# One run of Gram strips a block, unit transposes behind the layer work, the last layers spread out, and an eighth gather slot, in a DLRM interaction tower

## The chip, the cores and the metric

The kernel runs on one core of one Trainium2 chip. The metric is the device time of the launch in microseconds (us), the median of three runs. A profiled execution of the same program has its own time beside its span.

## The reference

The batch has 2048 samples. Each sample looks up 26 embedding rows of 128 floats, one per table, and has one dense row. All pairs among the 27 vectors are multiplied (a Gram matrix, of which the 351 entries above the diagonal are kept), the dense row is appended, and three layers follow:

```python
e = jnp.stack([tbl_0[ids[:, 0]], ..., tbl_25[ids[:, 25]]], axis=1)
all_emb = jnp.concatenate([bottom_output[:, None, :], embeddings], axis=1)
gram = jnp.einsum('bfd,bgd->bfg', all_emb, all_emb)
h = jnp.concatenate([z, r_bottom_output], axis=1)
h = jnp.maximum(h @ W_top1 + b_top1, 0.0)   # 479 -> 512
h = jnp.maximum(h @ W_top2 + b_top2, 0.0)   # 512 -> 256
y = h @ W_top3
```

## The kernel before, in words

The batch is 16 tiles of 128 samples; a tile is four blocks of 32 samples; two tiles are a pair (`GROUPS` is 8). Every engine walks through the 64 blocks with its own hand-written program, and semaphores alone tie them together; no scheduler moves anything.

An embedding gets to the chip in one of two ways. Sixteen tables (20 in the first and the fifth pair) are **gathered** by POOL: a *unit* is four indirect DMAs of 128 rows into one of the `RING` slots of `X`, and POOL starts unit n when TensorE's semaphore `xt_full` says that unit n - RING + 1 (counted from one) has been transposed. The 68 units are one per block, and four extra ones for the tiles that have 20 gathered tables (one a tile). TensorE **transposes** a unit (`transposes`, L329, four instructions) into one PSUM bank, and ScalarE copies it into `XT` (`move_xt`, L471 and L475).

The ten smallest tables (six in the first and fifth pair) are **looked up** on TensorE: VectorE writes one-hot columns (`one_hot`, L496), and TensorE multiplies a table part by them (`lookups`, L366). A pair's lookups are 180 products (100 for six tables); they are done during the blocks of the pair before, 22 or 23 a block, or 12 or 13. ScalarE places the result in `XT` (`place_hot`, L604).

**Gram strips** (`gram`, L346): each sample's 27x26 products, 32 samples a block. The profile shows two passes, each a weight load and a matmul, for a sample: 128 instructions a block. After the four blocks of a tile VectorE transposes the result (`z_transpose`, L504) and folds it, TensorE transposes it again (`z_transposes`, L385), and the **layers** follow: `layer1` (L404 and L407, four column chunks a pair), ScalarE's `relu` (L625), `layer2` (L419), VectorE's `layer3` (L535). In the text, M is a block's portion of layer 1 or layer 2: there is one in six of the eight blocks of a pair, from the third tile on.

In `step(b)` of TensorE a block's lookups and its strips are cut into two runs (`RUNS = 2`), and the transposes of the next block's unit stand between:

```python
lookup_run(b, 0)
for n in UNITS_OF.get(b + 1, [])[-1:]:
    transposes(n)
gram(b, 0)
for run in range(1, RUNS):
    lookup_run(b, run)
    gram(b, run)
mlp(b // BLOCKS, b % BLOCKS)
```

So the strips of block b use a unit transposed one block earlier.

## Time and profile before

| | |
|---|---|
| median of 3 runs | 545.93 us (545.55 to 548.54) |
| profiled execution | 541.64 us, span 538.8 us |
| TensorE matmul busy | 409.3 us, 76% of the span |
| TensorE weight load busy | 351.0 us, 65% |
| POOL busy | 266.6 us, 49% |
| VectorE busy | 257.0 us, 48% |
| ScalarE busy | 116.9 us, 22% |
| mean granted TensorE clock | 0.895 of full speed |

What lies outside the span is 2.8 us. The first 52.7 us fill the pipeline, the seven pairs of tiles that still do lookups take until 497.7 us, and the last two tiles and the end of the layers take the rest. Busy shares are averages over these stages.

### The profile page before, as it was taken

The page shows a single profiled execution, that of the slowest core. Times are in us where ns is not written, and L with a number is a line of the kernel's source. Part 1 is how long each engine was busy: PE and PEld are TensorE (multiplying, and loading weights), DVE is VectorE, ACT ScalarE, POOL GpSimd, SP SyncE. Part 2 cuts the span into 40 slices and gives each one's busy share as a digit, 9 for nine tenths or more (in the row PEclk, how much of TensorE's full clock was granted, in tenths as well). Part 3 has the DMA queues.
Part 4 walks back from the last instruction along what each step waited for, and adds up shares of the span by engine and source line. Part 5 has one row for each costly group of instructions (what it writes and reads, how often), then busy time and mean ns, then how long its engine had stood idle before and what let it go on. Part 6 is the DMA issues. An engine that isn't in the chain of part 4 may idle for free.

```text
span 538.8 us, 14045 instructions
## 1 busy us (share of the span) xinstructions
PE 409.3 (76%) x6112; PEld 351.0 (65%) x6112; DVE 257.0 (48%) x781; ACT 116.9 (22%) x218; POOL 266.6 (49%) x281
## 2 busy tenths in 40 slices
PE   3515875878979878886887686797887987888797
PEld 3505654766767767675676465686775876767686
DVE  6606854564444654455332353455554555442323
ACT  3203432111212222031212022121121222203221
POOL 6774664554525355345556356354552556534100
PEclk9765995889979899899999599698997989989899
DMA  7524463122102021111132121012110211111000
GB/s 211 159 57 105 147 190 129 40 67 65 41 21 69 27 70 38 28 51 35 49 75 64 32 65 44 22 42 69 51 50 26 56 41 42 38 31 36 18 4 1
DMA packets 16684, 32.42 MB, mean 60 GB/s; under 512 B 5488, under 2 KB 8176, under 8 KB 16496
## 3 DMA queue, kind: packets, MB, share of 16 engines
q0 software_dynamic: 8704, 17.84, 13.0%
q1 hardware_dynamic: 7920, 13.69, 8.2%
q8 instruction: 48, 0.79, 0.6%
q14 instruction: 12, 0.10, 0.1%
HBM read 31.50 MB, written 0.01 MB: 58 GB/s over the span
## 4 chain that ended last, share of the span: by engine, by line
PE 54%; another core or an unknown queue 18%; DVE 13%; issue 12%; ACT 2%; DMA 1%; SPq 0%; ACTq 0%; DVEq 0%
PE hot_ps L366 24%; DVE onehot L496 9%; PE gram_ps L346 9%; PE h_ps L407 7%; PE h_ps L419 5%; PE xt_ps L329 4%; PE h_ps L404 3%; DVE tab L545 1%; DVE Z L504 1%; PE zt_ps L385 1%; DMA stage_sb<-in_hot_dram 1%; ACT XT L604 0%; ACT tab L633 0%; DVE h L535 0%
## 5 line engine op out<-in xcount | busy, mean ns | idle before, releaser
L318 POOL DMA_INDIRECT X<-in_table_dram,rows_sb x272 | 265.2, 975 | 233.2 <-PE xt_ps L329 130.2
L496 DVE TENSOR_SCALAR onehot<-ids_wide,row_value 128x256 fp32r<-128x256 int16 x640 | 193.3, 370 | 154.7 <-remote 113.8
L366 PE MATMUL hot_ps<-onehot,tab 128*128 128x256 f32 x1280 | 214.0, 314 | 45.9 <-ACT tab L633 27.2
L366 PEld LDWEIGHTS hot_ps<-onehot,tab 128*128 128x128 f32 x1280 | 182.1, 207 | 58.5 <-issue 33.5
L346 PE MATMUL gram_ps<-XT 128*27 128x26 f32 x4096 | 74.8, 194 | 60.7 <-issue 50.9
L346 PEld LDWEIGHTS gram_ps<-XT 128*27 128x27 f32 x4096 | 54.7, 108 | 89.6 <-issue 77.2
L475 ACT COPY XT<-xt_ps 128x512 f32<-128x512 f32 x64 | 38.8, 607 | 250.3 <-PE xt_ps L329 178.8
L604 ACT COPY XT<-hot_ps 128x256 f32<-128x256 f32 x72 | 49.4, 686 | 67.9 <-remote 43.6
L329 PE MATMUL xt_ps<-ident,X 128*128 128x128 f32 x272 | 45.6, 282 | 10.0 <-issue 5.6
L407 PE MATMUL h_ps<-stage_sb,w_sb 128*128 128x256 f32 (+3 forms) x198 | 50.8, 397 | 0.0
L419 PE MATMUL h_ps<-w_sb,stage_sb 128*128 128x256 f32 x128 | 37.7, 444 | 10.0 <-issue 8.1
L407 PEld LDWEIGHTS h_ps<-stage_sb,w_sb 128*128 128x128 f32 (+1 forms) x198 | 40.0, 212 | 6.3
L329 PEld LDWEIGHTS xt_ps<-ident,X 128*128 128x128 f32 x272 | 33.1, 145 | 13.4 <-issue 12.1
L419 PEld LDWEIGHTS h_ps<-w_sb,stage_sb 128*128 128x128 f32 x128 | 26.3, 216 | 15.1 <-issue 9.1
L504 DVE STREAM_TRANSPOSE Z<-gram_ps 128x832 f32<-128x832 f32 x16 | 16.8, 1050 | 34.1 <-remote 30.4
L526 DVE COPY stage_sb<-zt_ps 128x384 f32<-128x384 f32 x16 | 8.9, 558 | 45.9 <-remote 39.4
L625 ACT ACTIVATE stage_sb<-h_ps,b_sb 128x256 f32<-128x256 f32 (+1 forms) x33 | 13.4, 455 | 80.0 <-remote 56.5
L545 DVE TENSOR_TENSOR tab<-stage_sb,tab 128x512 fp32r<-128x512 f32 (+1 forms) x25 | 15.3, 637 | 22.6 <-ACT tab L633 19.0
L404 PE MATMUL h_ps<-bottomT,w_sb 128*128 128x256 f32 (+1 forms) x66 | 23.6, 443 | 0.1
L535 DVE TENSOR_TENSOR h<-h_ps,vec_sb 128x256 f32<-128x256 f32 x16 | 6.7, 416 | 18.0 <-PE h_ps L419 13.4
L633 ACT CAST tab<-stage_sb 128x512 fp32r<-128x512 f32 (+1 forms) x25 | 13.4, 593 | 5.8 <-DMA stage_sb<-in_hot_dram 5.7
L404 PEld LDWEIGHTS h_ps<-bottomT,w_sb 128*128 128x128 f32 x66 | 11.0, 207 | 1.1 <-ACT stage_sb L625 0.2
(32 smaller groups left out, 59.7 us busy)
## 6 DMA issues: line engine op xcount, KB each, us to landing
ids_wide<-in_hot_ids_dram SPq DMA_DIRECT2D x14, 320.0 KB
X<-in_table_dram,rows_sb POOLq DMA_INDIRECT x272
stage_sb<-in_hot_dram SPq DMA_DIRECT2D x15, 256.0 KB
stage_sb<-in_hot_dram SPq DMA_DIRECT2D x10, 192.0 KB
bottomT<-in_bottom_t_dram SPq DMA_DIRECT2D x8, 128.0 KB
w_sb<-in_w_dram SPq DMA_DIRECT2D x1, 1024.0 KB
w_sb<-in_w_dram SPq DMA_DIRECT2D x1, 512.0 KB
vec_sb<-in_vecs_dram SPq DMA_DIRECT2D x1, 256.0 KB
```

The source lines that it names most:

```text
L318: pool.indirect_dma_start(X[:, n % RING, k, :], None, table, bass.IndirectOffsetOnAxis(idx[:, column:column + 1], 0)).then_inc(gathered[n ...
L329: mm = pe.transpose(xt_ps[:, P * k:P * (k + 1)], X[:, n % RING, k, :], ident[:])
L346: mm = pe.matmul(gram_ps[PAD * q:PAD * q + SLOTS, group // GROUPS_PER_BANK, at:at + NG], sample, sample[:, 1:SLOTS], start=True, stop=True)
L366: mm = pe.matmul(hot_ps[i % 2][:, 0:WIDE], tab[u][:, part, D * c:D * (c + 1)], onehot[p % ONEHOTS][:, c - PIECE[u][h], :], start=(c == 0 a ...
L404: pe.matmul(h1_bank(g, c), w1_sb[:, len(CHUNKS), P * c:P * (c + 1)], bottomT[:, bottom:bottom + count, :], start=True, stop=False)
L407: mm = pe.matmul(h1_bank(g, c), w1_sb[0:k, j, P * c:P * (c + 1)], ZT[g % 2][0:k, j, 0:count, :], start=False, stop=(j == len(CHUNKS) - 1))
L419: mm = pe.matmul(h2_ps[:, 0:N2], h1T[:, c, P * (t % 2):P * (t % 2 + 1)], w2_sb[:, c, :], start=(c == 0), stop=(c == C1 - 1))
L475: copy(XT[:, t % XTILES, PAD * j:PAD * (j + 1), 0:ALWAYS].rearrange("d s (k f) -> d s k f", f=FOUR), xt_ps[:].rearrange("d (k s f) -> d s ...
L496: compared = dve.tensor_scalar(onehot[p % ONEHOTS][:, c - PIECE[u][h], :], ids_wide[:, u, :], row_value[:, c:c + 1], None, ALU.is_equal)
L504: dve.transpose(Z[:].rearrange("p g (b m) -> p g b m", b=2), gram_ps[:, :, 0:NG * GROUPS_PER_BANK].rearrange("p b (m g) -> p g b m", g=NG) ...
L545: dve.tensor_tensor(tab[u][:, 1, at], stage[q % STAGES][:, 0:at.stop - at.start], tab[u][:, 0, at], ALU.subtract).then_inc(part1, 1)
L604: act.copy(XT[:, at:at + 2, :, hot_slot(u)], hot_ps[i % 2][:, 0:WIDE].rearrange("d (t s) -> d t s", t=2)).then_inc(hot_placed, 1)
```

## The change: what it does

On TensorE a block now does all its lookups, then all 32 strips in one run, then an extra unit's transposes if there is one, then M, and last the transposes of the next block's unit. The two runs are gone.

The last two tiles have a step of their own (`last_step`): layer 1 of tiles 12 and 13 is done in two blocks, two chunks in each; layer 1 of tile 14 in the first two blocks of tile 15 and its layer 2 in the third; and after the last strips the four products of layer 1 with the dense row of tile 15 stand ahead of the transposes that they do not need (`bottoms_last`).

`RING` is 8, so POOL fills eight slots at the start and each later unit waits for a transpose one unit earlier; for the room in SBUF `dynamic_dma_scratch_size` is 2048 for 4096. VectorE does `layer3` after the first freed one-hot piece of a block instead of after all, ScalarE moves the next unit at the end of its step, and the splitting of the four late tables is spread over six steps for four.

```diff
-RING = 7
+RING = 8
-RUNS = 2
+SPLIT_STEPS = 6
...
             def step(b):
-                for n in UNITS_OF.get(b + 1, [])[:-1]:
-                    transposes(n)
-                lookup_run(b, 0)
-                for n in UNITS_OF.get(b + 1, [])[-1:]:
-                    transposes(n)
-                gram(b, 0)
-                for run in range(1, RUNS):
-                    lookup_run(b, run)
-                    gram(b, run)
+                lookups(*slice_of(b))
+                gram(b)
+                for n in UNITS_OF[b + 1][:-1]:
+                    transposes(n)
                 mlp(b // BLOCKS, b % BLOCKS)
+                transposes(UNITS_OF[b + 1][-1])
+
+            def last_step(b):
+                t, j = b // BLOCKS, b % BLOCKS
+                if t == TILES - 2:
+                    gram(b)
+                    if j == 0:
+                        z_transposes(t - 1)
+                    if j < 2:
+                        layer1(len(JOBS) - 3, 2 * j)
+                        layer1(len(JOBS) - 3, 2 * j + 1)
+                    else:
+                        layer2(t - 4 + j)
+                if t == TILES - 1:
+                    if j == 0:
+                        z_transposes(t - 1)
+                    if j < 2:
+                        layer1(len(JOBS) - 2, 2 * j)
+                        layer1(len(JOBS) - 2, 2 * j + 1)
+                    if j == 2:
+                        layer2(t - 1)
+                    gram(b)
+                if b < TILES * BLOCKS - 1:
+                    transposes(UNITS_OF[b + 1][0])
...
             for u in range(HOT_BASE):
                 lookups(0, PRODUCTS[0][u], PRODUCTS[0][u + 1])
-                if u >= 3 and u - 3 in UNITS_OF[0]:
-                    transposes(u - 3)
+                if u == 2:
+                    transposes(UNITS_OF[0][0])
+                if u == 4:
+                    transposes(UNITS_OF[0][1])
...
+            bottoms_last()
             z_transposes(TILES - 1)
-            layer2(TILES - 2)
             for c in range(C1):
-                layer1(len(JOBS) - 1, c)
+                layer1_last(c)
             layer2(TILES - 1)
...
-    nc = _bacc.Bacc("TRN2", target_bir_lowering=False, num_devices=1, dynamic_dma_scratch_size=4096)
+    nc = _bacc.Bacc("TRN2", target_bir_lowering=False, num_devices=1, dynamic_dma_scratch_size=2048)
```

TensorE's program, in a block of the third tile that has a portion of layer 1; before (L366 lookups, L329 unit transposes, L346 strips, L404 and L407 layer 1):

```order
L366 MATMUL hot_ps<-onehot,tab 128x256 x11
L329 MATMUL xt_ps<-ident,X 128x128 x4
L346 MATMUL gram_ps<-XT 27x26 x16
L366 MATMUL hot_ps<-onehot,tab 128x256 x12
L346 MATMUL gram_ps<-XT 27x26 x16
L404 MATMUL h_ps<-bottomT,w_sb 128x256
L407 MATMUL h_ps<-stage_sb,w_sb 128x256 x3
```

The same place in the changed kernel (L373 lookups, L354 strips, L402 and L405 layer 1, L335 transposes):

```order
L373 MATMUL hot_ps<-onehot,tab 128x256 x23
L354 MATMUL gram_ps<-XT 27x26 x32
L402 MATMUL h_ps<-bottomT,w_sb 128x256
L405 MATMUL h_ps<-stage_sb,w_sb 128x256 x3
L335 MATMUL xt_ps<-ident,X 128x128 x4
```

What moved: the transposes, whose semaphore lets POOL go on, stood ahead of 32 strips, a half of the lookups and M, and now stand behind all of them; the strips of a block, in two runs of 16 with 11 or 12 lookups between, are one run of 32.

The end of TensorE's program, from the last strips on; before (L385 transposes of the folded Gram matrix, L419 layer 2):

```order
L346 MATMUL gram_ps<-XT 27x26 x32
L404 MATMUL h_ps<-bottomT,w_sb 128x128
L407 MATMUL h_ps<-stage_sb,w_sb 128x128 x3
L404 MATMUL h_ps<-bottomT,w_sb 128x128
L407 MATMUL h_ps<-stage_sb,w_sb 128x128 x3
L419 MATMUL h_ps<-w_sb,stage_sb 128x256 x4
L385 MATMUL zt_ps<-ident,folded 128x128 x2
L385 MATMUL zt_ps<-ident,folded 95x128
L419 MATMUL h_ps<-w_sb,stage_sb 128x256 x4
```

The end of the changed kernel (L417 the products of `bottoms_last`, L387 the same transposes, L426 the rest of layer 1, L438 layer 2):

```order
L354 MATMUL gram_ps<-XT 27x26 x32
L417 MATMUL h_ps<-bottomT,w_sb 128x128
L417 MATMUL xt_ps<-bottomT,w_sb 128x128
L417 MATMUL hot_ps<-bottomT,w_sb 128x128 x2
L387 MATMUL zt_ps<-ident,folded 128x128 x2
L387 MATMUL zt_ps<-ident,folded 95x128
L426 MATMUL h_ps<-stage_sb,w_sb 128x128 x3
L426 MATMUL xt_ps<-stage_sb,w_sb 128x128 x3
L426 MATMUL hot_ps<-stage_sb,w_sb 128x128 x6
L438 MATMUL h_ps<-w_sb,stage_sb 128x256 x4
```

What moved: the two layer 2 portions of tiles 13 and 14 and half of layer 1 of tile 14 are gone from behind the last strips to blocks ahead of them, and only the four products with the dense row stand between the strips and the transposes.

## Rows read from the trace of the kernel before

**Rows 1.** Windows: us; PE, PEld, DVE, ACT, POOL busy (count); PEclk, DMA share, GB/s.

```profile
52.70:115.90 63.20, 47.84 (x742) 40.32 (x741) 39.75 (x122) 18.00 (x35) 36.66 (x38) 0.85 0.41 123
178.70:241.90 63.20, 52.03 (x784) 44.48 (x778) 33.06 (x105) 13.18 (x25) 30.79 (x33) 0.95 0.16 43
241.90:302.10 60.20, 42.88 (x704) 35.91 (x702) 22.11 (x67) 11.14 (x22) 35.92 (x39) 0.91 0.22 56
302.10:370.70 68.60, 54.69 (x783) 46.16 (x782) 32.36 (x103) 13.90 (x26) 33.13 (x35) 0.88 0.18 46
497.70:538.80 41.10, 35.11 (x690) 30.31 (x685) 11.30 (x27) 9.14 (x21) 2.34 (x3) 0.96 0.03 8
```

**Rows 2.** Timeline of PE, one block: start, us, line, count, [idle before <-releaser].

```profile
140.90 0.60 PE L329 MATMUL xt_ps<-ident,X 128*128 128x128 f32 x4
141.43 0.42 PE L346 MATMUL gram_ps<-XT 128*27 128x26 f32 x32
141.78 1.69 PE L366 MATMUL hot_ps<-onehot,tab 128*128 128x256 f32 x12
143.39 0.42 PE L346 MATMUL gram_ps<-XT 128*27 128x26 f32 x32
143.74 0.70 PE L404 MATMUL h_ps<-bottomT,w_sb 128*128 128x256 f32 x2
...
145.39 1.71 PE L366 MATMUL hot_ps<-onehot,tab 128*128 128x256 f32 x10
147.78 0.38 PE L366 MATMUL hot_ps<-onehot,tab 128*128 128x256 f32 x1 [0.69 <-issue]
148.00 0.60 PE L329 MATMUL xt_ps<-ident,X 128*128 128x128 f32 x4
```

**Rows 3.** Timeline of POOL: first and last gather of that block.

```profile
142.05 0.95 POOL L318 DMA_INDIRECT X<-in_table_dram,rows_sb  x1 [2.41 <-PE xt_ps L329]
...
145.81 0.94 POOL L318 DMA_INDIRECT X<-in_table_dram,rows_sb  x1 [0.30 <-issue]
```

**Rows 4.** Timeline of DVE, behind the strips that ended at 143.8.

```profile
147.91 1.05 DVE L504 STREAM_TRANSPOSE Z<-gram_ps 128x832 f32<-128x832 f32 x1 [3.54 <-remote]
```

**Rows 5.** Windows two from a burst's start to TensorE's stop, one without gathers, one slow.

```profile
142.05:146.82 4.77, 4.77 (x62) 4.29 (x61) 2.11 (x7) 0.77 (x2) 3.79 (x4) 1.00 0.18 45
149.15:151.28 2.13, 2.13 (x58) 1.90 (x58) 1.84 (x7) 0.75 (x2) 1.82 (x2) 1.00 0.12 31
505.96:535.60 29.64, 29.34 (x540) 25.84 (x541) 7.83 (x18) 7.54 (x18) 0.00 (x0) 1.00 0.01 2
155.16:161.09 5.93, 5.93 (x25) 5.21 (x21) 2.89 (x11) 0.00 (x0) 0.00 (x0) 0.50 0.01 3
```

**Rows 6.** Timeline of PE in the next block, second run of strips and M.

```profile
150.96 0.49 PE L346 MATMUL gram_ps<-XT 128*27 128x26 f32 x15
...
155.16 1.22 PE L404 MATMUL h_ps<-bottomT,w_sb 128*128 128x256 f32 x2
156.17 2.77 PE L407 MATMUL h_ps<-stage_sb,w_sb 128*128 128x256 f32 x6
158.38 2.91 PE L366 MATMUL hot_ps<-onehot,tab 128*128 128x256 f32 x11
```

**Rows 7.** Timeline of PE: the wait for Z ahead of tile 14.

```profile
503.01 0.97 PE L346 MATMUL gram_ps<-XT 128*27 128x26 f32 x64 [2.92 <-DVE Z L504]
```

**Rows 8.** Timelines of POOL and ACT at the start: the 28th gather, and ScalarE's next copy.

```profile
39.03 0.95 POOL L318 DMA_INDIRECT X<-in_table_dram,rows_sb  x1 [0.30 <-issue]
...
43.18 0.66 ACT L604 COPY XT<-hot_ps 128x256 f32<-128x256 f32 x1 [21.02 <-remote]
```

**Rows 9.** Timelines of DVE and PE at the end.

```profile
524.51 1.04 DVE L504 STREAM_TRANSPOSE Z<-gram_ps 128x832 f32<-128x832 f32 x1
...
526.10 0.34 DVE L517 COPY_PREDICATED folded<-fill_mask,Z 128x144 f32<-128x144 int32 x1
...
529.06 0.55 DVE L526 COPY stage_sb<-zt_ps 128x384 f32<-128x384 f32 x1
```

More of the change, by code:

```diff
@@ L40 @@
 GROUPS = TILES // 2
-HOTS = [HOT_BASE, HOT, HOT, HOT, HOT_BASE, HOT, HOT, HOT]
+LAST = 2 * BLOCKS * (GROUPS - 1)
+HOTS = [HOT_BASE if n % (GROUPS // 2) == 0 else HOT for n in range(GROUPS)]
+LATE = HOTS.index(HOT)
 FIRST = [sum(HOTS[:n]) for n in range(GROUPS + 1)]
@@ L280, in _ @@
             load_low_ids(1)
-            for q in range(FIRST_PIECE[HOT_BASE], FIRST_PIECE[HOT_BASE + 1]):
-                load_piece(q)
+            load_late(0)
             load_high_ids(1)
-            for q in range(FIRST_PIECE[HOT_BASE + 1], FIRST_PIECE[HOT]):
-                load_piece(q)
+            for b in range(1, SPLIT_STEPS):
+                load_late(b)
             load_bottom(1)
@@ L330, in transposes, with gram, strips @@
                 mm.then_inc(xt_full, 1)
-            def gram(b, run):
+            def gram(b):
                 t, j = b // BLOCKS, b % BLOCKS
-                if run == 0:
-                    pe.wait_ge(xt_moved, UNITS_OF[b][-1] + 1)
-                    if j == 0:
-                        pe.wait_ge(hot_placed, FIRST[t // 2 + 1])
-                        pe.wait_ge(bottom_placed, t + 1)
-                        wait(pe, z_ready, t)
-                count = PAD // RUNS
-                for pos in range(PAD * j + count * run, PAD * j + count * (run + 1)):
+                pe.wait_ge(xt_moved, UNITS_OF[b][-1] + 1)
+                if j == 0:
+                    pe.wait_ge(hot_placed, FIRST[t // 2 + 1])
+                    pe.wait_ge(bottom_placed, t + 1)
+                    wait(pe, z_ready, t)
+                strips(t, j)
+            def strips(t, j):
+                for pos in range(PAD * j, PAD * (j + 1)):
                     group, q = pos // 4, pos % 4
@@ L372, in lookups @@
                         mm.then_inc(piece_used, 1)
-            def lookup_run(b, run):
-                n, low, high = slice_of(b, run, run + 1)
-                lookups(n, low, high)
             def z_transposes(t):
@@ L408, in layer1, with bottoms_last, layer1_last @@
                                    ZT[g % 2][0:k, j, 0:count, :], start=False, stop=(j == len(CHUNKS) - 1))
+                mm.then_inc(h1_full, 1)
+            def bottoms_last():
+                g = len(JOBS) - 1
+                wait_bottom(pe, TILES - 1)
+                pe.wait_ge(h1_moved, C1 * g)
+                pe.wait_ge(xt_moved, len(UNITS))
+                pe.wait_ge(hot_placed, len(LOOKUPS))
+                for c in range(C1):
+                    pe.matmul(h1_bank(g, c), w1_sb[:, len(CHUNKS), P * c:P * (c + 1)],
+                              bottomT[:, (TILES - 1) % BOTTOMS, :], start=True, stop=False)
+            def layer1_last(c):
+                g = len(JOBS) - 1
+                if c == 0:
+                    pe.wait_ge(zt_moved, TILES)
+                for j, k in enumerate(CHUNKS):
+                    mm = pe.matmul(h1_bank(g, c), w1_sb[0:k, j, P * c:P * (c + 1)],
+                                   ZT[g % 2][0:k, j, 0, :], start=False, stop=(j == len(CHUNKS) - 1))
                 mm.then_inc(h1_full, 1)
@@ L551, in step @@
                     z_transpose(t - 1)
-                if j == 2 and t > 0:
+                if j == 2 and 0 < t < TILES - 2:
                     move_zt(t - 1)
-                for p in pieces_ended(b):
+                freed = pieces_ended(b)
+                for p in freed[:1]:
+                    one_hot(p + ONEHOTS)
+                if 3 <= t < TILES - 2 and t % 2 == 1 and j == 3:
+                    layer3(t - 3)
+                for p in freed[1:]:
                     one_hot(p + ONEHOTS)
@@ L593, in _ @@
         def _(act):
-            def moves(b):
-                for n in UNITS_OF.get(b, []):
-                    move_xt(act, nc.scalar.copy, n)
             def place_hot(i):
@@ L652, in step @@
                     place_bottom(t + 1)
-                if b < SOMETIMES:
-                    u = HOT_BASE + b
-                    for q in range(FIRST_PIECE[u], FIRST_PIECE[u + 1]):
-                        split_first(q)
-                if t == TILES - 1 and j >= 2:
-                    relu(len(JOBS) - 2, 2 * (j - 2))
-                    relu(len(JOBS) - 2, 2 * (j - 2) + 1)
+                for q in LATE_PIECES[PER_STEP * b:PER_STEP * (b + 1)]:
+                    split_first(q)
+                for n in UNITS_OF.get(b + 1, []):
+                    move_xt(act, nc.scalar.copy, n)
             for u in range(HOT_BASE):
@@ L665, in _ @@
                     place_hot(u - 1)
-                if u >= 4 and u - 4 in UNITS_OF[0]:
-                    move_xt(act, nc.scalar.copy, u - 4)
+                if u == 3:
+                    move_xt(act, nc.scalar.copy, UNITS_OF[0][0])
+                if u == 5:
+                    move_xt(act, nc.scalar.copy, UNITS_OF[0][1])
             place_hot(HOT_BASE - 1)
```

70 lines of the change are left out of this document (38 added, 32 removed).

## The prediction

> **What bounds the kernel now.** I read the busy shares first, then cut the span by pairs of tiles, then read one block on TensorE and POOL side by side. The seven pairs that do lookups take 497.7 - 52.7 = 445.0 us, 63.6 us each on the mean [rows 1]. TensorE is the busiest engine, but a block is not set by its work alone. In the block of [rows 2] its own work, start to start, is 0.53 (transposes) + 0.35 + 1.61 (12 lookups) + 0.35 (strips, twice) + 1.65 (layer 1) and 1.41 (11 lookups, from twelve in 1.61) = 5.90 us, and the block takes 148.00 - 140.90 = 7.10. The difference is a stop just ahead of the last lookup, booked as "issue".
>
> POOL explains that stop. The transposes end at 141.50; the four gathers start at 142.05 and end at 145.81 + 0.94 = 146.75, so a burst of gathers is 4.70 us long and begins 0.55 after the transposes [rows 3]. Two things happen on TensorE during a burst. First, its semaphores come late: the strips end at 143.8, but VectorE, which waits for them, starts at 147.91, 1.16 us behind the burst's end [rows 4]. Second, TensorE runs out of instructions. From the burst's start to the stop it ran 62 + 61 = 123 instructions in one block and 58 + 58 = 116 in the next, though the time was 4.77 us in one and 2.13 in the other [rows 5]. I read eight more such stretches, with 104 to 121. So it is a number of instructions, not a time: some 118 after POOL begins, then a trickle until about 1.3 us after POOL ends. At the end of the kernel, where POOL does nothing, 1081 run in 29.64 us with TensorE 99% busy [rows 5].
>
> The block of before is thus a loop: 0.55 to the burst, 4.70 burst, 1.25 until the next transposes start (148.00 - 146.75), 0.53 transposes: 7.03 against 7.10 measured. It fits because 64 cheap strip instructions run in the 0.55 us ahead of the burst, and the 118 then cover the 24 of the lookups, the other strips, M (16) and nearly all of the next lookups. Where the first strips come late, for the wait on Z, the 118 end inside the second run: 15 of 32 strip passes are done at 151.3, and the rest and M wait for POOL. M starts at 155.16, which is 1.31 behind the end of that burst (149.15 + 4.70) [rows 6]. That block is the picture of what the change makes everywhere.
>
> **The change part by part.** *The new order in a block.* The transposes end, and 0.55 us later the burst starts; in that time 5 of 23 lookups run. The other 18 are 36 instructions, so 118 - 36 = 82 are left of the 128 of the strips. At 0.134 us a lookup (1.61 for 12) the strips stop about 2.9 us after the burst's start. The trickle over the 2.8 us that remain gives some 20 instructions (in rows 6, seventeen passes, 34 instructions, took 3.6 us and the release), and the last strips and M come behind the burst. M then starts 1.31 after its end as in [rows 6], takes 1.65, and only then come the transposes that let POOL go on. A block with M: 0.55 + 4.70 + 1.31 + 1.65 + 0.53 = 8.74 us, for 7.1. A block without: 7.09.
>
> Per pair with six portions of M, two blocks without, and 0.7 us for the two Z transposes on the path (estimated at the 0.35 of a like run of cheap instructions): 52.4 + 14.2 + 0.7 = 67.3. The first pair has no M: 56.7 + 0.7. Three steps have an extra unit (one in each of the first, fourth and fifth pair); each is another burst, with its release and start 4.70 + 1.3 + 0.55 = 6.6 us. Sum: 64.0 for the first pair, 73.9 for the fourth and fifth, 4 x 67.3 = 269.2 for the other four: 481.0 against 445.0, so **+36.0**. The gains are inside this sum: with the strips behind the burst and nothing waiting on late semaphores, Z is ready during M and the lookups, and layer 3's first step, which now stands earlier in VectorE's block, no longer comes too late for layer 2. I let both waits vanish. Merging the runs also drops about 0.15 us of change-over a block, but that lies in the time TensorE waits for POOL, so it counts nothing; if nothing held TensorE it would be 8 us.
>
> *The clock.* In [rows 6] M took 158.38 - 155.16 = 3.22 us for 1.65: behind the nearly idle stretch the granted clock was 0.50, its level of 1.2 GHz [rows 5], and I found such a fall behind each of five stretches like it. The change puts 2.9 us of near idleness into every block. With M at half clock that is +1.57, and +0.5 for the transposes. Below, zero; above, 36 blocks x 2.1 = 76. Lookups at half clock cost nothing (they run during the burst), and they shorten the idle stretch behind them to about 1 us, so I expect the fall in every second block: 18 x 1.3 = **+23**. The Trainium skill, TensorE: Matmul & The Clock Gate, section "The HAM clock gate", says that the clock falls back after idle time; the trace agrees (0.50 behind the stretch, 1.00 in the windows ahead of it).
>
> *RING = 8.* In steady state POOL waits for each transpose as before, so the slot brings nothing there. At the start POOL issues 32 gathers in one go for 28. ScalarE waited 21.02 us for a TensorE semaphore of work long done, and it came 3.2 us behind the last gather (39.03 + 0.95) [rows 8]. Four more gathers of 1.25 us: **+5.0** (between 0, if another thing let it go, and 5). At the other end the last burst is over one block sooner: 8.74 becomes the 5.90 of work: **-2.8**. The halved DMA scratch: gathers follow each other at 0.30 us, with no sign that POOL waits for room; I cost it at nothing.
>
> *The end.* TensorE is full there, so layers moved between blocks cost and save nothing. The wait of 2.92 us for Z [rows 7] goes. Behind the last strips VectorE needs 526.44 - 524.5 = 1.9 us until the fold is done, of which the four dense products (1.6) cover most; then the copy of Z (0.55 [rows 9]) and its hand-overs, which layer 2 of tile 14 covered before, are bare: 1.5 in all. Net **-1.4**.
>
> *Spread splits, VectorE's layer 3, ScalarE's order:* all lie beside the burst. If that cover went, the move of a unit (0.6 us) would stand ahead of the strips once a block.
>
> Sum against the profiled time: 541.6 + 36.0 + 23 + 5.0 - 2.8 - 1.4 = 601.4 us. The median of the runs shown was 4.3 above the profiled execution; I forecast 603.
>
> **The rivals.** *Faster: the stops are not tied to the number of instructions after POOL begins.* The Trainium skill, Runtime: NRT & Kernel Launch, section "Instruction fetch mechanics", says that fetching code is mostly hidden. By that the shortage has another cause, say the interleaving of strips and lookups itself. What it would do here, from rows: a block costs its 5.90 us of work less 0.15, at least the 6.6 of POOL's own loop; seven pairs with 59 bursts at 6.6 and 2.0 us a pair for other waits give 403, that is -42, but the transposes behind M still hold POOL back by up to 1.65 in 36 blocks, half of which I count: +30. With +5.0, -1.4: 533. It decides if TensorE runs more than about 180 instructions (36 + 128 + 16) behind a burst's start; the counts of 104 to 123 speak against it, the even count is my reading of ten stretches only.
>
> *The same: the trickle is enough.* If 46 strip instructions get through in 2.8 us, M starts with the release, 8.1 a block with M (0.6 less, 36 times), and the clock stays up (the sum without it is 578): 578 - 22 = 556; with the waits gone entirely and no loss at the start, 546.
>
> *Far slower: the halved scratch holds gathers back.* If each gather but the first waited for the one before to land (at least another 1.2 us), bursts get 3.6 longer, 59 times: +212, 815. Nothing in the profile speaks for it.
>
> *The eighth slot does nothing, or the burst at the start does not hold the semaphores:* 598. It is inside the likeliest case.
>
> **How the numbers follow.** Likeliest case, block loop lengthened by M: 0.77, own range 575 to 635 (clock from 0 to somewhat over half its bound). Trickle enough: 0.07, 546 to 560. Faster: 0.14, 520 to 540. Scratch: 0.02. To hold 8 in 10, I leave out the faster case and the scratch, and what lies above 632: 553 to 632. A measurement of this kernel tells 0.5% (2.7 us) from no change. Faster by more than that: 0.14; within (half of the trickle case): 0.04; slower: 0.82.
>
> **What would show it.** In the profile after, the starts of bursts in blocks with M lie 8.7 to 10 us apart; the strips' run is cut once a block, some 2.9 us behind the burst's start, by idle time booked as issue; M starts 1.3 us behind the burst's end; the waits for Z and of layer 2 are gone; at the start POOL issues 32 gathers in a row and ScalarE's long wait ends near 48 us for 43.2; TensorE's mean clock is below 0.895. It is wrong if the strips run uncut during a burst, if bursts lie less than 7.5 us apart, or if single gathers get longer.

## The result and the profile after

| | before | after |
|---|---|---|
| median on one chip, side by side | 548.2 us (544.7 to 552.2, 10 runs) | 625.4 us (622.8 to 627.0, 10 runs) |
| profiled execution; its span | 541.64; 538.8 us | 627.59; 625.9 us |
| mean granted TensorE clock | 0.895 | 0.842 |

The change makes the kernel slower by 14%: the ratio is 1.140, with a 95% interval of 1.136 to 1.144. The forecast was 603 us, slower, between 553 and 632. The sign, the mechanism and the range were right; the number was 22 us low. A ratio compares only executions in the faster of the two groups that a kernel's times sometimes form, so it can differ a little from the quotient of two medians.

The page of the changed kernel (busy us, share of the span, instructions):

```profile
PE 439.3 (70%) x6112; PEld 381.6 (61%) x6112; DVE 260.4 (42%) x781; ACT 117.8 (19%) x218; POOL 269.1 (43%) x281
L324 POOL DMA_INDIRECT X<-in_table_dram,rows_sb x272 | 267.8, 985 | 308.3 <-PE xt_ps L335 233.5
L354 PE MATMUL gram_ps<-XT 128*27 128x26 f32 x4096 | 93.1, 197 | 130.7 <-issue 125.6
```

The counts of instructions are those of before, and GpSimd's gathers take what they took, 0.94 us in the median; two of the 272, at 65.15 and 71.39, took 5.93 and 3.40. TensorE idles 125.6 us ahead of strips with "issue" as the reason, which is to say that it waits for nothing that the profile shows; GpSimd waits 233.5 us for transposes. TensorE's busy time grew by 30 us (409.3 before) although its work is the same, which already says that much of it ran at the lower clock.

One block of the changed kernel on TensorE, beside [rows 2, 6] (start, us, line, count, idle ahead and its releaser):

```profile
145.08 0.80 PE L402 MATMUL h_ps<-bottomT,w_sb 128*128 128x256 f32 x2
145.67 2.77 PE L405 MATMUL h_ps<-stage_sb,w_sb 128*128 128x256 f32 x6
148.23 0.96 PE L335 MATMUL xt_ps<-ident,X 128*128 128x128 f32 x4
148.95 3.00 PE L373 MATMUL hot_ps<-onehot,tab 128*128 128x256 f32 x23
151.87 0.66 PE L354 MATMUL gram_ps<-XT 128*27 128x26 f32 x38
153.01 0.18 PE L354 MATMUL gram_ps<-XT 128*27 128x26 f32 x1 [0.47 <-issue]
153.72 0.25 PE L354 MATMUL gram_ps<-XT 128*27 128x26 f32 x3 [0.53 <-issue]
154.46 0.18 PE L354 MATMUL gram_ps<-XT 128*27 128x26 f32 x1 [0.49 <-issue]
155.17 0.40 PE L354 MATMUL gram_ps<-XT 128*27 128x26 f32 x21 [0.52 <-issue]
155.50 0.97 PE L402 MATMUL h_ps<-bottomT,w_sb 128*128 128x256 f32 x2
156.26 2.77 PE L405 MATMUL h_ps<-stage_sb,w_sb 128*128 128x256 f32 x6
158.82 0.80 PE L335 MATMUL xt_ps<-ident,X 128*128 128x128 f32 x4
```

GpSimd's gathers in the same stretch, beside [rows 3]:

```profile
149.47 0.94 POOL L324 DMA_INDIRECT X<-in_table_dram,rows_sb  x1 [5.72 <-PE xt_ps L335]
...
153.22 0.94 POOL L324 DMA_INDIRECT X<-in_table_dram,rows_sb  x1 [0.30 <-issue]
159.88 0.94 POOL L324 DMA_INDIRECT X<-in_table_dram,rows_sb  x1 [5.72 <-PE xt_ps L335]
```

The burst runs from 149.47 to 154.16. The strips get 38 of their 64 passes, and then one to three every 0.7 us; the other 21 come at 155.17, and M starts at 155.50, 1.34 behind the burst. M runs 3.32 us for 1.65, the transposes follow it, and the next burst starts 10.41 us after this one. Two windows, from a burst's start to the cut and the M behind it, beside [rows 5]:

```profile
149.47:152.40 2.93, 2.93 (x59) 2.76 (x58) 2.57 (x9) 1.06 (x2) 2.32 (x3) 1.00 0.13 29
155.50:158.90 3.40, 3.40 (x17) 2.63 (x10) 1.05 (x1) 0.00 (x0) 0.00 (x0) 0.54 0.02 5
```

59 + 58 = 117 instructions behind the burst's start, as the 123 and 116 of before; then M at a granted clock of 0.54.

The stops don't coincide with the transfers of instructions that the trace records. Its instruction queue q8 moves 48 packets, 0.79 MB, in the whole run, in the kernel before and in the changed one alike; between 149.4 and 155.6, the burst and the cut together, the trace has packets of the gathers' queue alone, and they fill 17% of the DMA engines' time.

**Where the 87.1 us of span lie**, from the ends of the strips in both traces:

| stretch | before | after | difference | forecast |
|---|---|---|---|---|
| start to the end of the first block's strips | 59.4 | 64.3 | +4.9 | +5.0 |
| from there to the end of the seventh pair's strips | 438.3 | 515.5 | +77.2 | +36.0 + 23 |
| from there to the end | 41.1 | 46.1 | +5.0 | -2.8 - 1.4 |

### The profile page after: what moved, and what is told of

Same layout as the page of the kernel before. It is cut to its first block, busy times and chain, and to the rows that moved or that the text cites. A ratio compares the mean times of both kernels' runs of the same rounds, so it can differ in the third digit from the quotient of the medians.

```text
span 625.9 us, 14043 instructions
## 1 busy us (share of the span) xinstructions
PE 439.3 (70%) x6112; PEld 381.6 (61%) x6112; DVE 260.4 (42%) x781; ACT 117.8 (19%) x218; POOL 269.1 (43%) x281
## 4 chain that ended last, share of the span: by engine, by line
PE 68%; issue 23%; another core or an unknown queue 5%; ACT 2%; DVE 1%; DMA 0%; DVEq 0%
PE hot_ps L373 26%; PE gram_ps L354 14%; PE h_ps L405 9%; PE h_ps L438 7%; PE xt_ps L335 6%; PE h_ps L402 4%; PE zt_ps L387 1%; ACT tab L677 1%; ACT XT L514 0%; ACT XT L648 0%; DMA rows_sb<-in_rows_dram 0%; DVE stage_sb L567 0%; PE hot_ps L426 0%; DVE Z L543 0%
## 5 line engine op out<-in xcount | busy, mean ns | idle before, releaser
L324 POOL DMA_INDIRECT X<-in_table_dram,rows_sb x272 | 267.8, 985 | 308.3 <-PE xt_ps L335 233.5
L373 PE MATMUL hot_ps<-onehot,tab 128*128 128x256 f32 x1280 | 186.0, 304 | 41.1 <-issue 23.6
L373 PEld LDWEIGHTS hot_ps<-onehot,tab 128*128 128x128 f32 x1280 | 173.8, 209 | 43.4 <-issue 25.4
L354 PE MATMUL gram_ps<-XT 128*27 128x26 f32 x4096 | 93.1, 197 | 130.7 <-issue 125.6
L354 PEld LDWEIGHTS gram_ps<-XT 128*27 128x27 f32 x4096 | 67.1, 109 | 158.7 <-issue 145.4
L405 PE MATMUL h_ps<-stage_sb,w_sb 128*128 128x256 f32 (+3 forms) x192 | 62.4, 477 | 0.0
L405 PEld LDWEIGHTS h_ps<-stage_sb,w_sb 128*128 128x128 f32 (+1 forms) x192 | 49.4, 266 | 10.9
L335 PE MATMUL xt_ps<-ident,X 128*128 128x128 f32 x272 | 48.4, 307 | 9.1 <-issue 9.1
L335 PEld LDWEIGHTS xt_ps<-ident,X 128*128 128x128 f32 x272 | 37.5, 159 | 15.7 <-issue 10.6
L438 PE MATMUL h_ps<-w_sb,stage_sb 128*128 128x256 f32 x128 | 46.2, 524 | 0.0
L438 PEld LDWEIGHTS h_ps<-w_sb,stage_sb 128*128 128x128 f32 x128 | 33.5, 275 | 7.0
L402 PE MATMUL h_ps<-bottomT,w_sb 128*128 128x256 f32 (+1 forms) x64 | 28.7, 541 | 1.3 <-DVE stage_sb L567 1.3
L402 PEld LDWEIGHTS h_ps<-bottomT,w_sb 128*128 128x128 f32 x64 | 13.1, 253 | 2.7 <-DVE stage_sb L567 1.8
(36 smaller groups left out, 64.3 us busy)
```

The source lines that it names most:

```text
L324: pool.indirect_dma_start(X[:, n % RING, k, :], None, table, bass.IndirectOffsetOnAxis(idx[:, column:column + 1], 0)).then_inc(gathered[n ...
L335: mm = pe.transpose(xt_ps[:, P * k:P * (k + 1)], X[:, n % RING, k, :], ident[:])
L354: mm = pe.matmul(gram_ps[PAD * q:PAD * q + SLOTS, group // GROUPS_PER_BANK, at:at + NG], sample, sample[:, 1:SLOTS], start=True, stop=True)
L373: mm = pe.matmul(hot_ps[i % 2][:, 0:WIDE], tab[u][:, part, D * c:D * (c + 1)], onehot[p % ONEHOTS][:, c - PIECE[u][h], :], start=(c == 0 a ...
L402: pe.matmul(h1_bank(g, c), w1_sb[:, len(CHUNKS), P * c:P * (c + 1)], bottomT[:, bottom:bottom + count, :], start=True, stop=False)
L405: mm = pe.matmul(h1_bank(g, c), w1_sb[0:k, j, P * c:P * (c + 1)], ZT[g % 2][0:k, j, 0:count, :], start=False, stop=(j == len(CHUNKS) - 1))
```

## The experiments

The theory from the prediction is called B here: a burst of gathers leaves TensorE some 118 instructions and then a trickle, so it matters which work stands where between the transposes and the burst. The rival S says that the shortage belongs to how instructions are mixed, whatever GpSimd does.

**One gather in four (e7).** The changed kernel, with one gather a unit; the four transposes all read it, so three quarters of the gathered rows are left out.

```
-                for k in range(FOUR):
+                for k in range(1):
                     column = TILE_COLUMNS * t + ...
```

> The changed kernel, leaving out three of the four gathers of every unit (TensorE transposes the first gather's rows four times), so that POOL's bursts are 1 us for 4.7; TensorE's program is the same. Theory B: no run of strips is cut, semaphores come at once, a block takes TensorE's own 5.8 us or less, the start is 25 us shorter: 430 to 480 us. Rival S (the order on TensorE starves it by itself): strips are cut as before, 590 us or more.

Measured: 359.2 us (one run), granted clock 0.995. B's mechanism holds, and even its number was too timid. The second pair of tiles, window:

```profile
64.20:105.50 41.30, 41.04 (x771) 38.36 (x771) 30.24 (x103) 13.25 (x25) 8.94 (x8) 1.00 0.14 35
```

TensorE does a pair's 771 matmuls in 41.30 us and is busy for 41.04 of them; the changed kernel takes 74 for the same instructions. Nothing is wrong with the new order as TensorE's work; all but 0.3 us of a pair's loss comes with the bursts. This settles S. It does not tell GpSimd's work on a gather from the gather's own transfers, since both shrank to a quarter, and the order of before was not run this way.

**Each edit of the order by itself, in the kernel before (e1, e2).** e1 only puts the strips in one run; the transposes stay between the halves of the lookups.

```
                 for n in UNITS_OF.get(b + 1, [])[-1:]:
                     transposes(n)
+                lookup_run(b, 1)
                 gram(b, 0)
-                for run in range(1, RUNS):
-                    lookup_run(b, run)
-                    gram(b, run)
+                gram(b, 1)
                 mlp(b // BLOCKS, b % BLOCKS)
```

> The kernel before with one part of the change alone: the 32 strips of a block in one run; the transposes stay between the two halves of the lookups (11 lookups, transposes, 12 lookups, 32 strips, M). Theory B (a burst of four gathers begins 0.55 us behind the transposes, TensorE gets some 115 instructions in it and then next to none until 1.3 us behind the burst's end): the 128 strip instructions are cut 1.7 us behind the burst's start, and M and the next 11 lookups stand between the release and the next transposes, so bursts lie 8.5 us (no M) to 12 us (M) apart: 690 to 740 us, slower than the full change. Rival S (the long run of strips is what costs, wherever the transposes stand): as the full change, near 625. Rival P (TensorE's own work bounds): 540.

Measured: 744.4 us, ratio 1.365 (1.357 to 1.372), just above B's range. e2 only moves the block's last unit of transposes behind M, with ScalarE's moves at the end of its step; two runs of strips stay.

```
                 lookup_run(b, 0)
-                for n in UNITS_OF.get(b + 1, [])[-1:]:
-                    transposes(n)
                 gram(b, 0)
...
                 mlp(b // BLOCKS, b % BLOCKS)
+                for n in UNITS_OF.get(b + 1, [])[-1:]:
+                    transposes(n)
```

> The kernel before with the other part alone: the unit's transposes behind M, the strips still in two runs of 16 with lookups between (and ScalarE's move of the unit at the end of its step). Theory B: the second run of strips is cut by the same limit, M starts 1.3 us behind the burst's end and the transposes behind it, so bursts with M between them lie 8.7 to 10.3 us apart as in the full change: 610 to 630 us. Rival S: 545 to 555, since the strips are still in two runs.

Measured: 658.8 us, ratio 1.208 (1.201 to 1.215), far from S and well above B's 610 to 630: a miss in size. Both lose, and each alone loses more than the two together with the rest of the change (1.140). So the edits don't add up. A part of that gap may belong to ring and buffer: with those of before, the changed kernel's ratio is 1.190 (e10, below), close to e2's. In e1 the strips are cut as forecast, and with the transposes early the next burst still has to wait for M and half the lookups:

```profile
141.09 0.88 PE L346 MATMUL gram_ps<-XT 128*27 128x26 f32 x45
...
146.13 0.26 PE L346 MATMUL gram_ps<-XT 128*27 128x26 f32 x5 [1.20 <-issue]
146.33 2.59 PE L366 MATMUL hot_ps<-onehot,tab 128*128 128x256 f32 x11
148.72 1.05 PE L329 MATMUL xt_ps<-ident,X 128*128 128x128 f32 x4
```

There the eleven lookups behind the starved stretch run slowly (2.39 us from start to start, for 1.41 in [rows 2]), ahead of the transposes, where they hold GpSimd back; the changed order has all lookups behind the transposes, beside the burst. That this is why both edits together cost less than e1 alone is argued from such blocks; no run separates it.

**Ring and buffer (e3, e8, e9, e10).** I had costed these at nothing but the start. e3 is the kernel before with both edits and no other.

```
-RING = 7
+RING = 8
-    nc = _bacc.Bacc(..., dynamic_dma_scratch_size=4096)
+    nc = _bacc.Bacc(..., dynamic_dma_scratch_size=2048)
```

> The kernel before with eight slots in the ring and the smaller DMA scratch, nothing else. Theory B: 32 gathers in one go at the start hold TensorE's semaphores 5.0 us longer (the first strips end near 64.3 us for 59.4), and one block at the end is free of a burst: +3 to +5 us, ratio 1.005 to 1.009. Rival: the slot and the scratch are harmless, ratio 0.998 to 1.002; if the scratch held gathers back, single gathers get longer and the time is above 560.

Measured: 725.7 us, ratio 1.328 (1.322 to 1.334). B forecast 1.005 to 1.009: a miss by 180 us. Its single gathers are as long as before (0.94 us, 0.30 apart). What differs is when a burst starts. One block of e3 on TensorE:

```profile
172.32 0.60 PE L329 MATMUL xt_ps<-ident,X 128*128 128x128 f32 x4
172.85 0.42 PE L346 MATMUL gram_ps<-XT 128*27 128x26 f32 x32
173.21 1.70 PE L366 MATMUL hot_ps<-onehot,tab 128*128 128x256 f32 x12
174.83 0.70 PE L346 MATMUL gram_ps<-XT 128*27 128x26 f32 x19
176.00 0.30 PE L346 MATMUL gram_ps<-XT 128*27 128x26 f32 x5 [0.47 <-issue]
177.46 0.25 PE L346 MATMUL gram_ps<-XT 128*27 128x26 f32 x3 [1.16 <-issue]
...
179.15 1.22 PE L404 MATMUL h_ps<-bottomT,w_sb 128*128 128x256 f32 x2
```

GpSimd's timeline in e3, the first gather of the burst in that block and of the next:

```profile
173.20 0.94 POOL L318 DMA_INDIRECT X<-in_table_dram,rows_sb  x1 [8.02 <-PE xt_ps L329]
...
184.80 0.97 POOL L318 DMA_INDIRECT X<-in_table_dram,rows_sb  x1 [6.92 <-PE xt_ps L329]
```

The transposes end at 172.92, and the burst starts 0.28 us later; in [rows 2, 3] it was 0.55. The first run of strips starts 0.35 us ahead of the burst, for 0.62 before. TensorE then gets 12 lookups and 19 strip passes, some 62 instructions (74 with those under way at the burst's start), where it had 116 to 123. The second run of strips is cut in the middle, M waits behind it, and the next burst comes 11.60 us after this one.

So I formed theory E: the strips' 64 instructions of 0.35 us use up what TensorE has at hand, and a burst that starts ahead of their refill leaves it half as much. Four runs tell whether the unit, the buffer or the start does it. e8 is e3 with a ring of seven, so that only the buffer differs from the kernel before.

> The kernel before with seven units in the ring, and only the buffer of GpSimd's descriptors halved from 4096 to 2048. Eight units and 2048 together took the kernel before to 725.7 us, and in its trace a burst of gathers starts 0.26 us behind the semaphore of the transposes instead of 0.54 us. Theory D (the buffer's size sets that start, and the earlier start alone makes the loss): 700 to 730 us, the gathers at +0.26 us. Theory R (the eighth unit does it): 542 to 550 us, the gathers at +0.54 us.

Measured: 693.4 us, ratio 1.290 (1.276 to 1.303). The gathers start 0.28 us behind the transposes' end. The smaller buffer alone makes a loss of this kind, as D says, if somewhat less than its 700 to 730.

e9 has eight units and a buffer of 3072 (eight units with 4096 were not run, so the eighth unit was never measured by itself).

> The kernel before with eight units in the ring and the buffer of GpSimd's descriptors at 3072 instead of 4096. Theory R (the eighth unit does it): 715 to 735 us. Theory D (the buffer's size does): 545 to 555 us if 3072 still starts a burst 0.5 us behind the semaphore of the transposes, the 3 to 5 us being the start's four further gathers.

Measured: 690.3 us, ratio 1.295 (1.283 to 1.307), start at 0.28 us. Of the sizes tried only 4096 starts a burst at 0.55. The time lies nearer R's range than D's, which assumed a later start; e8 shows that the ring isn't needed for the loss.

e11 is e3 with a delay on GpSimd, a memset of one column and a wait for it, ahead of each burst:

```
                 wait(pool, xt_full, n - RING + 1)
+                if n >= RING:
+                    pool.memset(pad[:, 0:1], 0.0).then_inc(padded, 1)
+                    pool.wait_ge(padded, n - RING + 1)
```

> The kernel before with eight units in the ring and the buffer at 2048 (725.7 us), and a small memset of GpSimd with a wait for it behind each wait for the transposes, so that a burst starts 0.3 to 0.4 us later. Theory E (TensorE has so many instructions at hand, the 64 strips behind the transposes use them up in 0.35 us, and a burst that starts ahead of their refill leaves it half as many): the loss goes, 545 to 575 us. Theory R (eight units or the small buffer make the loss by another way, as by colliding transfers): 715 to 740 us.

Measured: 549.6 us (543.1 to 556.2, 4 runs) beside 533.4 of the kernel before on that chip, so 1.03 of it where e3 took 1.33. On the same chip e9, which also has eight units and starts its bursts at 0.28, takes 690.3: an added instruction and an added wait are worth some 140 us. One burst's start on GpSimd in e11:

```profile
149.41 0.10 POOL L319 MEMSET pad<- 128x1 f32 x1 [2.01 <-PE xt_ps L334]
149.78 0.95 POOL L323 DMA_INDIRECT X<-in_table_dram,rows_sb  x1 [0.27 <-POOL pad L319]
```

TensorE in the same block of e11:

```profile
149.28 0.42 PE L351 MATMUL gram_ps<-XT 128*27 128x26 f32 x32
149.63 1.68 PE L371 MATMUL hot_ps<-onehot,tab 128*128 128x256 f32 x12
151.24 0.37 PE L351 MATMUL gram_ps<-XT 128*27 128x26 f32 x24
151.82 0.25 PE L351 MATMUL gram_ps<-XT 128*27 128x26 f32 x4 [0.22 <-issue]
152.57 0.28 PE L351 MATMUL gram_ps<-XT 128*27 128x26 f32 x4 [0.50 <-issue]
153.28 0.38 PE L409 MATMUL h_ps<-bottomT,w_sb 128*128 128x256 f32 x1 [0.43 <-issue]
```

The burst now starts 0.50 us behind the first strip. That 0.2 to 0.3 us in the start of a burst make the loss, in this order of instructions, is shown by e8 and e11. What stands behind it is argued only, also that it is the first run of strips that must be ahead of the burst. E's count fits one way (62 instructions behind the start at 0.35 us, 72 here at 0.50, 116 to 123 at 0.62), but in this block of e11 the run is still cut; it recovers because the trickle is denser (stops of 0.2 to 0.5 us for 0.5 and 1.2) and M begins inside the burst.

e10 asks the same of the changed order: a ring of seven and 4096 in the changed kernel.

> The changed kernel with seven units in the ring and the buffer of GpSimd's descriptors at 4096, so that a burst starts some 0.28 us later again and the start has 28 gathers for 32. Here nothing but layer work stands ahead of the transposes, and the strips wait for ScalarE's move, so the later start hardly changes what TensorE gets behind a burst's start. Theory T (the order of the steps makes the loss): 610 to 640 us. Theory D' (ring and buffer make most of the loss in the changed kernel too, as they do alone in the kernel before): 540 to 580 us.

Measured: 631.5 us (631.0 to 636.5), ratio 1.190 (1.181 to 1.200) on a chip on which the kernel before takes 533.4. D' is out: ring and buffer don't make the changed kernel's loss. By the spans of the two traces (629.0 and 625.9) the start is 5.6 us shorter, the seven pairs 2.8 longer and the end 5.9 longer, and the strips are cut after the same count of instructions whether a burst starts at 0.28 or at 0.55.

These two traces are of different chips, though, and the ratios say more: 1.190 here against 1.140, and above the 1.12 to 1.17 that T's 610 to 640 us make of 546. The smaller buffer may have saved the new order time, since each burst now comes 0.27 us sooner behind the transposes that close the loop; over some fifty bursts that is an estimated 14 us. Or the kernels fare differently on the two chips, as e3 (725.7) and e9 (690.3) do with like starts. The changed kernel wasn't run on this chip, so this stays open.

**The old order in the changed kernel (e12).** All other edits to the work of TensorE and VectorE stay; ring and buffer are those of before, and so is the place of ScalarE's moves in a step. TensorE's step (up to the last eight blocks):

```
             def step(b):
-                lookups(*slice_of(b))
-                gram(b)
-                for n in UNITS_OF[b + 1][:-1]:
-                    transposes(n)
+                n, low, high = slice_of(b)
+                middle = (low + high) // 2
+                for unit in UNITS_OF[b + 1][:-1]:
+                    transposes(unit)
+                lookups(n, low, middle)
+                transposes(UNITS_OF[b + 1][-1])
+                gram(b)
+                lookups(n, middle, high)
+                strips(b // BLOCKS, b % BLOCKS, PAD // 2, PAD)
                 mlp(b // BLOCKS, b % BLOCKS)
-                transposes(UNITS_OF[b + 1][-1])
```

> The changed kernel with the order of before in all steps but the last eight: transposes ahead of and between the halves of the lookups, strips in two runs, ScalarE's moves ahead of its placings; seven units in the ring, buffer at 4096. It keeps the changed end and the changed first pair of table parts. Theory T (order, ring and buffer make the loss of the steady stretch; the changed end costs 5 to 11 us, as 46.1 us behind the seventh pair in the changed kernel and 52.0 us with a ring of seven stand against 41.1 us before): 1.00 to 1.03 of the kernel before, 545 to 562 us where that takes 546. A rival by which the other edits (VectorE's and ScalarE's orders, the spread layers) make a part of the pairs' loss: over 1.05 of it.

Measured: 538.6 us, ratio 1.011 (1.001 to 1.022). Window of its second pair and of its end:

```profile
118.80:178.80 60.00, 49.68 (x775) 43.00 (x771) 30.79 (x98) 12.86 (x25) 29.77 (x32) 0.94 0.19 49
487.50:537.80 50.30, 38.47 (x691) 32.50 (x685) 11.38 (x27) 9.14 (x21) 2.36 (x3) 0.93 0.03 7
```

The pairs are back at 60 us with VectorE's new orders and the spread splits in place, so these cost nothing there. The seven pairs together take 428.0 us in this trace, for 438.3 in that of the kernel before; in this batch the kernel before ran in 530.5 us for 545.93, so a part of these 10 us is not the kernel's. What is left of the loss lies in the changed end, which takes 50.3 us with a ring of seven, for the 41.1 of [rows 1].

**Two tries at a faster kernel (e4, e5, e6).** By B, the strips should run right behind the transposes, ahead of the burst, and the lookups and M in it. e4 does so in the kernel before (in the three steps with two units, the second stands behind the strips), and VectorE reads the strips' banks earlier for it, in step 3 of a tile instead of step 0 of the next.

```
                 for n in UNITS_OF.get(b + 1, [])[:-1]:
                     transposes(n)
-                lookup_run(b, 0)
-                for n in UNITS_OF.get(b + 1, [])[-1:]:
-                    transposes(n)
+                if len(UNITS_OF.get(b + 1, [])) < 2:
+                    for n in UNITS_OF.get(b + 1, []):
+                        transposes(n)
                 gram(b, 0)
-                for run in range(1, RUNS):
-                    lookup_run(b, run)
-                    gram(b, run)
+                gram(b, 1)
+                if len(UNITS_OF.get(b + 1, [])) == 2:
+                    transposes(UNITS_OF[b + 1][-1])
+                lookup_run(b, 0)
+                lookup_run(b, 1)
                 mlp(b // BLOCKS, b % BLOCKS)
```

> The kernel before with the strips in one run, as in the change, but right behind the transposes: transposes, 32 strips, 22 or 23 lookups, M (and VectorE's transpose for Z moved ahead of the last one-hots of a tile's fourth block). Theory B: most of the 128 strip instructions run in the 0.55 us ahead of the burst, and 28 + 46 + 16 + 8 that follow fit in the limit of some 115, so the next transposes are done inside the burst and bursts lie 6.6 us apart with or without M: 395 to 415 us for the seven pairs instead of 445, 500 to 520 us in all. Rival S (a run of 32 strips starves TensorE): slower than 600.

Measured: 546.4 us, ratio 1.001 (0.993 to 1.010): B's 500 to 520 missed, and S is out. No gain in all, though the fourth pair takes 57.8 us for 60.2 before. Others take up to 72.2, and this row of TensorE's timeline shows why:

```profile
415.33 0.63 PE L346 MATMUL gram_ps<-XT 128*27 128x26 f32 x45 [1.52 <-DVE Z L506]
```

Where the strips wait for Z first, they begin inside the burst (415.17) and are cut, and from this block's lookups to the next block's it is 12.4 us (408.55 to 420.98), for 7.1 in the block ahead. In the blocks read, the order is faster only as long as nothing holds the strips until the burst.

e5 makes GpSimd wait at the start for lookups, so that ScalarE's late semaphore [rows 8] comes sooner.

```
                 wait(pool, xt_full, n - RING + 1)
+                if 0 < n < HOT_BASE:
+                    pool.wait_ge(hot_full, n)
```

> The kernel before with one wait more on POOL: units 1 to 5 of the first seven are not gathered in one go, each waits for one more finished lookup. Theory B (TensorE's semaphores are held while gathers follow each other without a break): ScalarE's wait of 21 us at the start goes, and with it 15 to 20 us: 528 to 535 us. Rival (what held them is something else, such as the table loads or code loading): the wait stays and the time is 545 to 555, since gathers only come later.

Measured: 546.7 us, ratio 1.000 (0.990 to 1.010): a miss. ScalarE gets its early copies sooner, but the stop only moves. From 35.99 to 60.71 GpSimd now runs the units that follow in one go, and in it TensorE gets 18 matmuls in almost 20 us (window) and ScalarE waits 19.31 us for it:

```profile
44.60:64.36 19.76, 4.97 (x18) 3.83 (x19) 0.00 (x0) 0.61 (x1) 12.31 (x13) 0.52 0.16 46
```

e6 has the edits of e4 and e5.

> The two edits of the last two kernels together: strips right behind the transposes, and the paced start. Theory B: both gains add, 480 to 505 us. Rival: either is worth nothing, 500 or more.

Measured: 550.2 us, ratio 0.994 (0.981 to 1.008): no change that can be told, and B's third miss. None of the three beats the kernel before.

## Why the prediction was right, and where it was off

*What bounds the kernel.* Right. With a quarter of the gathers the same instructions run in 359 us (e7). The count of instructions held in the changed kernel: from 90 us on, some fifty bursts were cut after 94 to 122 instructions, most of them after 105 to 118 and 2.8 to 2.9 us behind the start (forecast 118 and 2.9). In the fourth pair, where only 12 or 13 lookups stand ahead of the strips, six bursts were cut after 94 to 100 instructions and only 1.4 to 1.6 us, which speaks for a count and against a time. As a law it is too simple, though: in e3 the windows of two blocks hold 42 + 32 = 74 and 36 + 24 = 60. The prediction read ten stretches of one kernel whose gap of 0.55 us hid the condition; that it lies in what runs right ahead of the burst is argued from e3 and e11.

*The block loop.* Right in its parts, and its sum partly by luck. The burst takes 4.69 us (4.70 forecast), M starts 1.34 behind it (1.31; in most blocks 1.3 to 1.5, in one of most pairs 2.0 to 2.2). But the burst starts 0.27 us behind the transposes, not 0.55, and M at full clock takes 1.83 us, not 1.65; the transposes take 0.60 to their end, from which the 0.55 is counted, and not 0.53. In the third pair's block whose M ran at full clock this makes 4.70 + 1.37 + 1.83 + 0.60 + 0.27 = 8.77 us (8.79 between the bursts' starts at 216.28 and 225.06), so the errors of -0.28 and +0.31 cancel and 8.74 was met. The blocks without M take 7.0 to 7.5 us (7.09), so the sign "less than 7.5 us apart" can only be meant for blocks with M.

*The clock.* Right in kind, mis-sized in number; this is the largest error. I expected the fall in every second of 36 blocks, 18 x 1.3 = 23 us. In the trace M runs at about half clock (2.7 us or more) in 29 of the 36, where before it was 2.5 us or more in 9, and such a block takes 10.4 us for 8.8: 29 x 1.6 = 46 (the 1.3 of the forecast had no working). The argument that lookups at half clock would shorten the next idle stretch was the step that failed, already in its premise. The transposes behind the slow M still ran at half clock (0.50 in 148.23:148.95), but the lookups behind them ran at full. Two windows of the changed kernel, these lookups, and a stretch of near idleness ahead of an M at full clock:

```profile
148.95:151.87 2.92, 2.92 (x25) 2.79 (x23) 2.04 (x7) 1.30 (x2) 1.90 (x2) 1.00 0.09 22
218.57:222.36 3.79, 1.46 (x66) 1.00 (x65) 0.81 (x4) 0.74 (x2) 1.89 (x2) 1.00 0.22 52
```

The strips are then cut as ever, and in 29 blocks M behind the near idleness is slow again. The second window shows that such a stretch isn't always followed by a fall: TensorE was busy for 1.46 of its 3.79 us, and the M behind it ran at 1.00. Why seven of the 36 were spared is open. Less 5 us by which the rest of the pairs' sum was too high, 46 for 23 is the 18 us by which the seven pairs exceed their forecast.

*The start.* Right to 0.1 us (+4.9 for +5.0), by the row that was named, though not without luck. The 32nd gather of the changed kernel on GpSimd, where [rows 8] have the 28th:

```profile
43.41 0.94 POOL L324 DMA_INDIRECT X<-in_table_dram,rows_sb  x1 [0.30 <-issue]
```

ScalarE's next copy in the changed kernel:

```profile
49.25 0.66 ACT L648 COPY XT<-hot_ps 128x256 f32<-128x256 f32 x1 [22.29 <-remote]
```

The copy came 4.9 us behind the last gather where it was 3.2 before, at 49.25 for "near 48". It was thus 6.1 us later, not 5.0, and the first strips made up 1.2 of that. In the kernel before the eighth unit and the smaller buffer moved the end of the first strips by 9.8 us (69.2 in e3).

*RING = 8 and the scratch at nothing.* No cost of the scratch shows in the changed kernel, but the reason given didn't cover it. "No sign that POOL waits for room" was true, and the price lay elsewhere: the smaller buffer starts a burst 0.27 us sooner, which costs 29% in the order of before (e8). In the new one no loss shows (in e10, with the larger buffer, the pairs are 2.8 us longer, not shorter, on another chip), and it may even have been a gain, as said there. By the same two traces the eighth unit was worth 5.9 us at the end for the 2.8 forecast, and cost 5.6 at the start.

*The end.* Mis-sized, and with the wrong sign: -1.4 forecast (-4.2 with the ring's share), +5.0 measured. The 2.92 us for Z went, as forecast, and no burst is left there. But with no lookups between them, transposes and strips meet, and the strips wait for ScalarE's move of the unit:

```profile
584.17 0.74 PE L354 MATMUL gram_ps<-XT 128*27 128x26 f32 x64 [0.69 <-ACT XT L514]
584.84 0.55 PE L387 MATMUL zt_ps<-ident,folded 128*128 128x128 f32 x3
586.04 0.70 PE L402 MATMUL h_ps<-bottomT,w_sb 128*128 128x256 f32 x2 [0.65 <-DVE stage_sb L567]
...
617.22 0.55 PE L387 MATMUL zt_ps<-ident,folded 128*128 128x128 f32 x3 [0.94 <-DVE folded L556]
618.42 0.93 PE L426 MATMUL h_ps<-stage_sb,w_sb 128*128 128x128 f32 x6 [0.65 <-DVE stage_sb L567]
```

Five such waits of 0.69 are 3.4 us, two like the one at 586.04 are 1.3, the M that opens the stretch at half clock is another 1.3, and the chain behind the last strips shows 0.94 + 0.65 = 1.6 of bare waits for the 1.5 that was named. That is 7.6, less 2.9 for Z: 4.7 of the 5.0. The -2.8 that the forecast gave the ring finds no place beside these. The prediction had the price of the uncovered move ("0.6 us ahead of the strips once a block") under the spread splits, but did not ask where the cover, the lookups, ends by itself.

*The rivals.* "Faster: the stops are not tied to the number of instructions after POOL begins" is out: the trace shows the cut in block after block, and e7 shows whose it is. The Trainium skill, Runtime: NRT & Kernel Launch, section "Instruction fetch mechanics", has code fetching as mostly hidden; no run here shows whether the 125.6 us of "issue" ahead of strips are code fetching, and in the burst shown no recorded transfer of instructions ran, so the page is neither borne out nor contradicted. What failed in this rival is only that the order starves TensorE without GpSimd. "The trickle is enough" is out for the changed kernel; e11 shows that a denser trickle can exist. "The halved scratch holds gathers back" is out: they are 0.94 us long and 0.30 apart.

*The number.* The sum gave 601.4 us for the profiled execution, and 4.3 more for the median would have been 605.7; the 603 that was stated has no working for the difference. The profiled execution took 627.59, 26 us over the sum: 18 in the pairs and 9 at the end, less 1 outside the span.

## What to carry to other kernels

Where GpSimd gathers in bursts, look at which instructions TensorE has ahead of a burst's start and in its first 3 us: here long matmuls did well in the burst and runs of short ones did not, least of all where the next burst's release stood behind them. Test an order with its buffer sizes as a whole: moving transposes, merging runs and halving a buffer each cost 21 to 36% alone, and together with the rest of the change 14%, so the sum of single edits says nothing. When a resource "isn't waited for", also check whether its size changes when an engine starts.

## What of the hardware was not expected

- The size of the buffer for GpSimd's descriptors set the time from the transposes' end to the first gather: 0.28 us at 2048 and 3072, 0.55 at 4096, with gathers of the same length. Why is open.
- 0.2 us more ahead of each burst was worth some 140 us with eight units in the order of before (690.3 in e9 to 549.6 in e11, on one chip). The kernel before sits 0.27 us beside a cliff of 29%.
- During a burst TensorE's instructions come in lumps of up to five strip passes about every 0.7 us. Whether a store of instructions drained and refilled, as E says, or another thing paces them, no run here separates.
- The same kernel before took 546 to 548 us in three batches of runs and 530 to 533 us in two, and the record has a chip 1 in both groups (547.1, and 530.5 later), so it may not be the chip alone. Hence ratios only against runs of the same batch.
